# An attention and expert kernel on one core: token quarters in array strips, and a new order around keys and ranks

**Trace summary.** How to read it: one execution, slowest core, us unless ns; L and a number is a source line. 1 busy time by engine, 2 the same in 40 slices (tenths; PEclk the granted TensorE clock), 3 DMA queues, 4 the chain that set the end, 5 groups by cost and what they waited for, 6 DMA issues and landing times.

```text
span 564.3 us, 10896 instructions
## 1 busy us (share of the span) xinstructions
PE 498.5 (88%) x3378; PEld 409.8 (73%) x3378; DVE 401.6 (71%) x1127; ACT 291.1 (52%) x579; POOL 231.4 (41%) x198
## 2 busy tenths in 40 slices
PE   3579899999999999999999989788899999889960
PEld 1327767967967967967967968777799999779850
DVE  3644849979978978988988976566667557665572
ACT  2243185285285275375376274255476665566540
POOL 6000132136236236336326336345230148854874
PEclk9969999999999999999999989999999999999995
DMA  4395200200200200200200105811322233443435
GB/s 133 130 428 235 75 1 1 75 1 25 85 6 19 84 9 19 72 22 19 60 33 20 48 9 138 228 38 34 96 80 86 73 108 99 135 131 100 149 124 188
DMA packets 29495, 48.24 MB, mean 85 GB/s; under 512 B 6544, under 2 KB 22672, under 8 KB 28944
## 3 DMA queue, kind: packets, MB, share of 16 engines
q1 hardware_dynamic: 24784, 37.25, 20.2%
q0 software_dynamic: 4672, 10.53, 6.1%
HBM read 23.43 MB, written 24.32 MB: 85 GB/s over the span
## 4 chain that ended last, share of the span: by engine, by line
PE 59%; DVE 10%; POOL 8%; issue 8%; DMA 6%; ACT 5%; SPq 3%; POOLq 1%; DVEq 0%; ACTq 0%
PE VV L612 18%; PE L L722 7%; PE S L713 6%; PE S L579 4%; PE S L597 3%; DMA slot_dram<-rows,slot_i 3%; PE VV L633 3%; PE VV L569 2%; PE L L672 2%; PE L L655 2%; PE L L684 2%; PE L L624 2%; DVE neg_max L1180 2%; DVE k_max L1238 2%; POOL vals L1117 1%
## 5 line engine op out<-in xcount | busy, mean ns | idle before, releaser
L612 PEld LDWEIGHTS VV<-v,probs 128*128 128x128 f32 x1024 | 122.0, 192 | 7.3 <-issue 1.9
L612 PE MATMUL VV<-v,probs 128*128 128x129 f32 x1024 | 122.7, 276 | 0.0
L1075 POOL DMA_INDIRECT slot_dram<-rows,slot_i x56 | 60.3, 1076 | 76.8 <-DMA slot_dram<-rows,slot_i 72.4
L1180 DVE TENSOR_REDUCE neg_max<-S 128x1 f32<-128x1024 f32 x64 | 75.2, 1211 | 6.7 <-PE S L579 6.3
L713 PE MATMUL S<-probs,w1s 128*128 128x256 f32 x320 | 76.0, 380 | 0.8 <-ACT probs L934 0.7
L722 PEld LDWEIGHTS L<-w2s,probs 128*128 128x128 f32 x592 | 71.8, 192 | 2.3 <-ACT probs L940 0.5
L722 PE MATMUL L<-w2s,probs 128*128 128x128 f32 x592 | 72.2, 275 | 0.3 <-ACT probs L940 0.3
L940 ACT ACTIVATE probs<-S,b1s 128x256 f32<-128x256 f32 x160 | 62.7, 477 | 15.7 <-PE S L713 15.3
L872 ACT ACTIVATE probs<-S 128x1024 f32<-128x1024 f32 x64 | 62.2, 1034 | 2.6 <-PE S L597 2.6
L713 PEld LDWEIGHTS S<-probs,w1s 128*128 128x128 f32 x320 | 57.7, 190 | 8.0 <-issue 1.4
L1449 DVE TENSOR_TENSOR probs<-L,b2s 128x256 f32<-128x256 f32 x37 | 15.7, 424 | 50.1 <-PE L L722 49.5
(11 more groups left out here) (171 smaller groups left out, 935.7 us busy)
## 6 DMA issues: line engine op xcount, KB each, us to landing
y_dram<-t_all SPq DMA_DIRECT2D x2, 2592.0 KB, 23.8
y_dram<-probs SPq DMA_DIRECT2D x40, 128.0 KB, 1.8
xg<-slot_dram SPq DMA_DIRECT2D x33, 129.0 KB, 2.1
xT<-in_xt SPq DMA_DIRECT2D x8, 512.0 KB, 3.4
xb<-in_x SPq DMA_DIRECT2D x8, 512.0 KB
slot_dram<-t_all SPq DMA_DIRECT2D x1, 2612.5 KB, 15.9
slot_dram<-t_all SPq DMA_DIRECT2D x1, 2612.0 KB, 10.1
w1s<-in_w SPq DMA_DIRECT2D x8, 256.0 KB, 3.0
```

Source lines behind the costliest of these rows:

```text
L612: last = pe.matmul(V[w % 2][:, n * (C + 1):(n + 1) * (C + 1)], probs[:, j, (2 * w + n) * P:(2 * w + n + 1) * P], v1[:, j, :], start=(j == ...
L1075: pool.indirect_dma_start(slot_dram, bass.IndirectOffsetOnAxis(ap=slot, axis=0), rows_of(d)[:, r, :], None)\
L1180: v.tensor_reduce(neg_max[:, r:r + 1], S[r % 2][:, :], AX.X, ALU.max, negate=True)\
```

**Starting point.**

| | us |
|---|---|
| median of 3 runs (567.62 to 572.32) | 569.0 |
| the profiled execution's own time | 566.14 |
| its span | 564.3 |
| TensorE (PE) busy | 498.5 (88%) |
| VectorE (DVE) busy | 401.6 (71%) |
| ScalarE (ACT) busy | 291.1 (52%) |
| GpSimd (POOL) busy | 231.4 (41%) |

**Computes.**

```python
# x: (8, 32, 32, 128) f32, that is 8 batches of 1024 tokens with 128 channels
# layer 0: attention with 16 channels for queries and keys
q, k, v = xf @ Wq + bq, xf @ Wk + bk, xf @ Wv + bv
attn = softmax(einsum('bic,bjc->bij', k, q), axis=-1)
x = gamma * einsum('bij,bjc->bic', attn, v) + x
# layer 1: linear attention, 8 heads of 16, on ln(t) reshaped to (n, d, hw)
K = softmax(keys, axis=3); Q = softmax(queries, axis=2)
context = einsum('nhkl,nhvl->nhkv', K, V)
t = t + (Wr @ einsum('nhkv,nhkl->nhvl', context, Q) + br)
# layer 1: switch feed-forward on ln(t), 8 experts, capacity 1280 each
probs = softmax(x @ gate_w + gate_b); idx = argmax(probs)
pos = (cumsum(one_hot, axis=0) * one_hot).sum(-1) - 1     # rank in the expert
kept = pos < C
y = (relu(buf @ w1 + b1) @ w2 + b2)[idx, pos] * (prb * kept)
t = t + nan_to_num(y)
```

**Modification.** The projection is made once for queries and keys (32 columns of weights), one matmul for each quarter of 256 tokens, with the four quarters in the four column strips of the array: the result stands on 128 partitions by 256 columns in one bank. The split into levels is three operations on 128 x 256. The selection is 24 matmuls of 32 rows (quarter, level, queries or keys), the quarters in the four row strips and in four banks, and one ScalarE copy empties queries and keys together. The second norm's lower half moves from VectorE to ScalarE. The key bias is one operation on a negated maximum. Keys are multiplied ahead of both halves of the values, the fourth transposed score ahead of the key transposes, and the rank matmuls stand behind those, in the context's bank, with VectorE's rank steps behind the context.

```diff
-    bqk = sb("bqk", [PARTS, 1])
+    bqk = sb("bqk", [P, 1])
...
-        qk_hi = sb("qk_hi", [PARTS, TOK], BF16)
-        qk_f = sb("qk_f", [PARTS, TOK])
-        qk_rest = sb("qk_rest", [PARTS, TOK])
-        qk_mid = sb("qk_mid", [PARTS, TOK], BF16)
-        qk_parts = sb("qk_parts", [PARTS, TOK], BF16)
-        q_stack = sb("q_stack", [P, TOK], BF16)
-        k_stack = sb("k_stack", [P, TOK], BF16)
+        qk_f = sb("qk_f", [P, QT])
+        qk_rest = sb("qk_rest", [P, QT])
+        qk_parts = sb("qk_parts", [P, LEVELS, QT], BF16)
+        stacks = sb("stacks", [P, 2, TOK], BF16)
+        q_stack, k_stack = stacks[:, 0, :], stacks[:, 1, :]
...
-        S = [ps(f"S{n}", [P, 1024]) for n in range(2)]
+        SS = ps("SS", [P, 2048])
+        S = [SS[:, 0:1024], SS[:, 1024:2048]]
         L = ps("L", [P, 1024])
         Lb = [L[:, 0:512], L[:, 512:1024]]
+        ranks = L[:, P:P + 2 * E]
...
-                for to, of in ((wqk, l0_wqk), (bqk, l0_bqk)):
-                    sp.dma_start(to[:, :], of).then_inc(first_loaded, 16)
+                for to, of in ((wqk[:, :], l0_wqk), (bqk[0:PARTS, :], l0_bqk), (bqk[PARTS:P, :], l0_bqk[0:P - PARTS, :])):
+                    sp.dma_start(to, of).then_inc(first_loaded, 16)
...
-                    for h in range(2):
-                        last = pe.matmul(V[h][0:PARTS, :], wqk[:, :], xT[:, h * 512:(h + 1) * 512],
+                    for j in range(QUARTERS):
+                        last = pe.matmul(V[0][j * QK:(j + 1) * QK, 0:QT], wqk[:, 0:QK], xT[:, j * QT:(j + 1) * QT],
                                          start=True, stop=True)
                     last.then_inc(qk_psum, 1)
 
                 def a_select(b):
                     pe.wait_ge(parts_ready, b + 1)
+                    past(pe, exp_done, R * b)
                     for n in range(2):
-                        past(pe, exp_done, R * b - 1 + n)
-                        for h in range(2):
-                            last = pe.matmul(S[1 - n][0:STACK, h * 512:(h + 1) * 512],
-                                             select_b[:, n * STACK:(n + 1) * STACK],
-                                             qk_parts[:, h * 512:(h + 1) * 512], start=True, stop=True)
-                        last.then_inc(sel_psum, 1)
+                        for level in range(LEVELS):
+                            for j in range(QUARTERS):
+                                rows = slice(j * QK, (j + 1) * QK)
+                                last = pe.matmul(SS[0:STACK, 512 * j + QT * n:512 * j + QT * (n + 1)],
+                                                 select_b[rows, level, n, :], qk_parts[rows, level, :],
+                                                 start=(level == 0), stop=(level == LEVELS - 1))
+                    last.then_inc(sel_psum, 1)
...
-                def c_rank(d):
+                def c_rank(d, c):
                     pe.wait_ge(cum_ready, d + 1)
+                    if c is not None:
+                        pe.wait_ge(kt_done, 2 * c + 2)
                     in_partition = one_hot[3][:, PAD + R - 1, :]
-                    pe.matmul(Lb[1][:, 0:E], tri_b[:, :], in_partition, start=True, stop=True)
-                    pe.matmul(Lb[1][:, E:2 * E], ones_b[:, :], in_partition, start=True, stop=True)\
+                    pe.matmul(ranks[:, 0:E], tri_b[:, :], in_partition, start=True, stop=True)
+                    pe.matmul(ranks[:, E:2 * E], ones_b[:, :], in_partition, start=True, stop=True)\
                       .then_inc(rank_psum, 1)
...
                     A(a_scores_t, 0)
                     A(a_scores_t, 1)
-                    D(c_rank)
+                    if c is None:
+                        D(c_rank, c)
+                    B(b_keys, d)
                     B(b_values, 0)
-                    B(b_keys, d)
                     B(b_values, 1)
...
+                    A(a_scores_t, 3)
                     B(b_keys_t, 0)
                     B(b_keys_t, 1)
                     if front_starts:
                         x_transpose(1, 0)
-                    A(a_scores_t, 3)
+                    if c is not None:
+                        D(c_rank, c)
                     B(b_context)
...
-                    of = VV[0:PARTS, :]
-                    nc.scalar.activation(qk_hi[:, :], of, ACT.Identity, bias=bqk[:, 0:1])
+                    of = V[0][:, 0:QT]
+                    nc.scalar.activation(qk_parts[:, 0, :], of, ACT.Identity, bias=bqk[:, 0:1])
                     nc.scalar.activation(qk_f[:, :], of, ACT.Identity, bias=bqk[:, 0:1]).then_inc(qk_read, 1)
 
-                def a_stack(b, n):
-                    act.wait_ge(sel_psum, 2 * b + n + 1)
-                    nc.scalar.activation((q_stack, k_stack)[n][0:STACK, :], S[1 - n][0:STACK, :], ACT.Copy)\
+                def a_stack(b):
+                    act.wait_ge(sel_psum, b + 1)
+                    nc.scalar.activation(stacks[0:STACK, :, :].rearrange("p n (j t) -> p n j t", j=QUARTERS),
+                                         SS[0:STACK, :].rearrange("p (j n t) -> p n j t", j=QUARTERS, n=2), ACT.Copy)\
                       .then_inc(stacked, 1)
...
                 def c_normalize(d):
                     act.wait_ge(ln_bias_ready[1], d + 1)
                     past(act, rows_ready, d)
-                    normalize(1, xn, lambda r: t2_all[:, bass.ds(d * TOK + r * C, C)], xn_act)
+                    past(act, xnt_psum, 2 * d)
+                    for n in range(2):
+                        normalize(1, range(R // 2 * n, R // 2 * (n + 1)), xn, lambda r: t2_all[:, bass.ds(d * TOK + r * C, C)],
+                                  xn_act)
...
-                    link(v.scalar_tensor_tensor(qk_rest[:, :], qk_hi[:, :], level[:, 0:1], qk_f[:, :],
-                                                ALU.mult, ALU.add))
-                    link.wait()
-                    link(v.tensor_copy(qk_mid[:, :], qk_rest[:, :]))
-                    past(dve, sel_psum, 2 * b)
-                    link.wait()
-                    v.scalar_tensor_tensor(qk_parts[:, :], qk_mid[:, :], level[:, 1:2], qk_rest[:, :],
-                                           ALU.mult, ALU.add).then_inc(parts_ready, 1)
+                    link(v.tensor_tensor(qk_rest[:, :], qk_f[:, :], qk_parts[:, 0, :], ALU.subtract))
+                    past(dve, sel_psum, b)
+                    link.wait()
+                    link(v.tensor_copy(qk_parts[:, 1, :], qk_rest[:, :]))
+                    link.wait()
+                    v.tensor_tensor(qk_parts[:, 2, :], qk_rest[:, :], qk_parts[:, 1, :], ALU.subtract)\
+                     .then_inc(parts_ready, 1)
...
-                    link(v.tensor_reduce(k_max[:, :], L[:, :], AX.X, ALU.max))
-                    link.wait()
-                    link(v.tensor_tensor(k_bias[:, 0:1], k_max[:, :], bk_c[:, :], ALU.add))
-                    link.wait()
-                    v.tensor_tensor(k_bias[:, 1:2], bk_c[:, :], k_bias[:, 0:1], ALU.subtract).then_inc(kbias_ready, 1)
+                    link(v.tensor_reduce(k_max[:, :], L[:, :], AX.X, ALU.max, negate=True))
+                    link.wait()
+                    v.tensor_scalar(k_bias[:, :], k_max[:, :], bk_c[:, 0:1], bk_c[:, 0:1], ALU.subtract, ALU.add)\
+                     .then_inc(kbias_ready, 1)
...
                     B(b_query, 0)
...
-                    D(c_rank, gate)
                     B(b_query, 1)
                     B(b_query_max)
                     B(b_key_max, key)
-                    D(c_position, gate)
                     D(c_rows)
                     D(c_weight, gate)
-                    D(c_slot, gate)
+                    if c is None:
+                        D(c_rank, gate)
+                        D(c_place, gate)
+                        D(c_position, gate)
+                        D(c_slot, gate)
...
                     B(b_context, key)
+                    if c is not None:
+                        D(c_rank, gate)
                     B(b_mix, key)
+                    if c is not None:
+                        D(c_place, gate)
+                        D(c_position, gate)
+                        D(c_slot, gate)
```

More of the change, by code:

```diff
@@ L55 @@
 K_LEVEL = (0, 1, 0, 1, 2, 0)
-PARTS = LEVELS * 2 * C8
+QUARTERS = 4
+QT = TOK // QUARTERS
+QK = 2 * C8
+PARTS = LEVELS * QK
 STACK = len(Q_LEVEL) * C8
 SHIFT = 3
-WIDTHS = (("ident", P), ("block", P), ("tri", P), ("select", 2 * STACK), ("first", E), ("level", 2), ("trash", 2),
+WIDTHS = (("ident", P), ("block", P), ("tri", P), ("select", LEVELS * 2 * STACK), ("first", E), ("trash", 2),
           ("filled", STEPS), ("begun", STEPS), ("index", E), ("tie", E))
@@ L74, in shape_constants @@
     c[:, AT["tri"]] = p[:, None] < p[None, :]
-    rows = [level * 2 * C8 + n * C8 + ch for n, levels in enumerate((Q_LEVEL, K_LEVEL))
-            for level in levels for ch in range(C8)]
-    c[rows, AT["select"].start + np.arange(2 * STACK)] = 1
+    for n, levels in enumerate((Q_LEVEL, K_LEVEL)):
```

(91 more changed lines are left out.)

**Outcome.** Slower: a run takes 3.7% more time than it did.

| | before | after |
|---|---|---|
| median (lowest to highest), us | 568.31 (566.36 to 572.32) | 590.78 (586.19 to 592.96) |
| span of the profiled execution, us | 564.3 | 587.2 |
| one steady turn, us | 42.81 | 43.62, in two of five turns 45.68 and 46.05 |
| from the first weighted sum of the last score turn to the end, us | 262.90 | 279.45 |

The ratio after to before is 1.037, with a 95% interval of 1.032 to 1.041: the change makes the kernel 22 us slower. A turn is counted here from one batch's first weighted-sum matmuls to the next batch's, read from the chain of waits.

A forecast was written before the change was run, and what follows sets the result against it. TensorE was taken to bound a steady turn (busy 41.54 of 42.80 us), while in the opening it waits. Opening -5.9 us and about -2 us over seven turns sum to about -8 us: 561.0 us, range 553.0 to 569.0.

The forecast's parts named there:

- the key exponential starts 0.7 us earlier in every turn: Steady turn, ScalarE: keys first and one bias operation remove 0.76 us of idle; the values' copy then binds, hence -0.7 us.
- net -0.3 us a turn: Steady turn: -0.7 us at the key exponential against 0.4 us of TensorE idle; about -2 us over seven turns.
- the later ranks are off the path: Steady turn: the later ranks, like the second norm's move to ScalarE, were said to be off the path.
- the shorter query-key projection adds nothing: Steady turn: the shorter projection lies in a stretch where TensorE waits anyway, so no gain was counted.
- The opening: Start of the kernel, where TensorE waits on a chain through the work cut: together -5.9 us.
- the splitting: Opening: three steps of 5.2 us in all, free size cut to a quarter, estimated 1.3 us; 3.9 us go.
- the one added load: Opening: one more small load ahead of the first matmul, costing perhaps 0.5 us.
- The second projection: Opening: second batch's query-key projection, 3.41 us on the chain, about 0.9 us in four column strips; 2.5 us go.
- The joint copy behind the selection: Steady turn: two copies of 1.01 us become one of about 1.9 us; TensorE idles an estimated 0.4 us before the scores.
- The strongest slower outcome named: Row strips do not overlap: selection takes 3.1 us, +2.1 us a turn, about 578 us; slower overall got chance 0.11.

**Why the prediction was wrong.**

A gain of about 8 us was forecast (561 us, range 553 to 569), and the kernel became 22 us slower (590.8 us).

The main cause is the order of two in-order lists. Keys ahead of both value halves costs 15 us: with the values' first half ahead of the keys again the kernel took 575.7 us, and with TensorE's order left as changed but ScalarE's two first exponentials moved ahead of the first values copy it took 575.6. The late rank steps cost 11 us: with them undone too it took 564.8. The two together are 26 us, more than the whole loss; the remaining parts together are worth 4 us, from 568.7 to 564.8 (ratio 0.995, 0.992 to 0.998).

Point by point:

- That the key exponential starts 0.7 us earlier in every turn: failed, and this is the first of the two steps that turned the forecast. It was said that with the keys first the key bias comes early and the values' copy then binds. The bias did come in time, but the copy itself was taken to stay where it was. On ScalarE it stands ahead of two exponentials and a second copy, and moving its matmuls behind the keys moved all of them: ScalarE idled 3.21 us ahead of the first copy and started the key exponential 2.1 us after its bias was ready. In place of the net -0.3 us a turn the traces show +0.8, and +3.3 and +3.2 in two turns whose context ran at the lower clock. With the two exponentials moved ahead of the copy, the key exponential did start earlier: 5.1 us after the first transposed scores, against 6.1 before the change and 6.5 after it, and a turn took 42.2 us instead of 42.8. The idea held only with both lists moved.
- That the later ranks are off the path: failed, the second such step. It is nearly true of the turns, where some 2 us were lost in all (within the spread of the runs), not of the hand-over to the experts: there GpSimd waited 5.02 and 3.43 us for the slots, and the second norm of the last batch stands in its list behind three scatters. With the values' first half ahead of the keys, undoing the late ranks in the last two turns alone gave 8.9 us (575.7 to 566.8).
- That the shorter query-key projection adds nothing, as TensorE waits in that stretch anyway: too kind. With the strips alone on the kernel before, the wait ahead of the key transposes grew from 0.24 to 1.52 us, and in three of five turns transposes and context took 1.6 and 2.7 us instead of 1.1 and 2.0 at a lower clock; these turns grew to 44.2 us from 42.8 before, and the kernel took 571.1 us against 568.7.
- The opening was mis-sized: the splitting fell from 5.3 to 1.1 us (1.3 estimated) and the projection left the chain, but of the 5.9 us forecast 4.1 had arrived at the first weighted sum, and 2.7 were left one turn later. The steps began 0.9 us later, where 0.5 was allowed for the one added load; the 0.5 was an assumption that no row gave. The second projection, put at a gain of 2.5 us, gave about 0.7: the next matmuls of the chain began 3.4 us earlier than before (30.62 against 34.01 us), of which 2.7 had been there at the first scores. The row maxima on VectorE, ending at 30.58 us with their splitting, held those matmuls in its place.
- The joint copy behind the selection was sized about right. TensorE reached the scores behind it 0.2 us late and its share of the chain there was 0.2 us longer (1.98 us of weighted sums and 1.03 us of scores, for 1.79 and 0.86 before); 0.4 was estimated.
- The strongest slower outcome named, row strips that do not overlap (about 578 us), did not happen. The 24 selection matmuls took 0.86 us from first to last, less than the four larger ones before (1.03). One after another they would take an estimated 3.1 us (24 times half of a quarter of 1.03), so the gain is about 3.6 times by this estimate. The Trainium skill, "TensorE: Matmul & The Clock Gate", section "Part 3: Packing small matmuls — row/col tiling", gives 3.07 times for four row strips of 512 columns. The estimate from this trace, for strips of 256 columns, is somewhat higher.

**What to carry to other kernels.**

When a matmul moves in TensorE's list, follow its consumer in the other engine's list, and everything that stands behind that consumer: an in-order engine passes the delay to work that had long been ready. Move the two lists together; here a swap of two lines on ScalarE was worth 15 us. A step that is off the path in a steady turn may be on it where a pipeline drains, so read the last turns on their own. And where a change shortens work inside a wait, look for ready work to bring forward into it: with the fourth transposed score moved there, and with the single key bias and the norm on ScalarE, the 1.52 us of wait were 0.31 and the kernel took 564.8 us instead of 571.1. Which of these parts was worth how much was not measured one by one.

**What the runs showed of the hardware.**

Little idle time came before a fall of TensorE's clock from 2.4 to 1.2 GHz, and the same list of work was not always granted the same clock. With the strips alone on the kernel before, a wait of 1.52 us stood ahead of the key transposes: the clock fell in three of five turns, and in the turn before these, with the same wait (1.53 us), it did not. The changed kernel, with waits of 0.71 and 0.85 us ahead of the query-key projection, lost the clock in two of five turns and kept it in three. With the ranks early and the keys still first, waits of 0.71 and 0.84 us stood at the same places and all five turns were granted the full clock. With the values' first half ahead of the keys and the ranks early, and the fourth transposed score left ahead of the key transposes, the wait there was 0.31 us, and the full clock was granted in all five turns too. What decides between the two stays open.

VectorE's first key-bias operation before the change had two tensor inputs and took 0.76 us while GpSimd was at work (at 204.05 us) and 0.16 us when it was not (at 76.85 us, one of the first turns); the single operation after, with a tensor and scalars, took 0.27 us beside GpSimd. That part of the change shortened its step; what it is worth alone was not measured.
